# Vision-tower kernel: attention loop of the first stage in five turns of two tiles, last stage ordered tile by tile

## What was changed

In the first attention loop a turn now handles two tiles. The scores of a pair fill one bank of PSUM (512 columns), the four transposes of a pair another, and every ScalarE and VectorE instruction of the loop covers twice the columns, except the row statistics, still one per tile. A one-column exponent is put ahead of the loop, so that the table of the exponent is loaded there. The residual rows are written in five calls inside the loop, from the third turn on. The buffers of the scores and of the transposed probabilities move to memory that is free by then.

In the last stage each engine's order is written anew, with beats, thread rows, transposes, copies and mix by the tile and not by the pair, and first and second expert layers mixed differently. The two routing calls cover eight and two tiles. The mixing shift, one row, was added to each tile by a product of `first` (a single row of ones) and `shift_row`; now one set of products writes it to all 128 rows, and GpSimd adds it to the rows of `x1`. The exponent's table is loaded right after the last square root. The measuring of thread norms is a call of its own, which no longer waits for the statistics right behind them.

```diff
-    def prime(t):
-        if t >= 2:
-            act.wait_ge(S["sub"], t - 1)
-        n = 0 if t < 4 else 1 if t < 8 else 2
-        act.wait_ge(s_in[n], 64)
-        nc.scalar.copy(ps[:, t % 2, 0:HJ].rearrange("p (n j) -> p n j", n=HEADS), bds[:, t, :].rearrange("p (j n) -> p n j", n=HEADS)).then_inc(S["bias"], 1)
-
+    def prime(q):
+        if q >= 2:
+            act.wait_ge(S["sub"], q - 1)
+        act.wait_ge(s_in[q // 2], 64)
+        nc.scalar.copy(ps[:, q % 2, :].rearrange("p (w n j) -> p w n j", w=2, n=HEADS),
+                       bds[:, 2 * q:2 * q + 2, :].rearrange("p w (j n) -> p w n j", n=HEADS)).then_inc(S["bias"], 1)
+
+    nc.scalar.activation(idle[:], ident[:, 0:1], ACT.Exp)
     act.wait_ge(S["primed"], 1)
     prime(0)
     prime(1)
     act.wait_ge(S["off2"], 4)
-    residual(range(0, TILES))
-    for t in range(TILES + 4):
-        if t < TILES:
+    for t in range(PAIRS + 4):
+        if t < PAIRS:
             act.wait_ge(S["sub"], t + 1)
             if t >= 2:
                 act.wait_ge(S["pt"], t - 1)
             nc.scalar.activation(pr[:, t % 2, :], sc[:, t % 2, :], ACT.Exp, scale=float(DH) ** -0.5).then_inc(S["e"], 1)
-        if t + 2 < TILES:
+        if t + 2 < PAIRS:
             prime(t + 2)
-        if t == 0:
-            act.wait_ge(S["ewo"], 16)
-            nc.scalar.activation(ew.wo_lo[:].rearrange("p e o -> p (e o)"), wo.rearrange("p e o -> p (e o)"), ACT.Abs, accum_out=asum[:, 2:3]).then_inc(S["asum"], 1)
-        if t == 5:
-            act.wait_ge(S["scale_o"], 2)
-            nc.scalar.activation(ew.wo_hi[:], wo, ACT.Copy, scale=scale[:, 5:6]).then_inc(S["wohi"], 1)
         u = t - 1
-        if 0 <= u < TILES:
+        if 0 <= u < PAIRS:
             act.wait_ge(S["pt"], u + 1)
             if u >= 2:
                 act.wait_ge(S["pv"], u - 1)
-            nc.scalar.copy(pt[:, u % 2, :], ps[:, 2 + u % 2, 0:2 * P]).then_inc(S["pt_sb"], 1)
+            nc.scalar.copy(pt[:, u % 2, :], ps[:, 2 + u % 2, :]).then_inc(S["pt_sb"], 1)
+        if 2 <= t < 7:
+            residual(range(2 * t - 4, 2 * t - 2))
+        if t == 2:
+            act.wait_ge(S["ewo"], 16)
+            nc.scalar.activation(ew.wo_lo[:].rearrange("p e o -> p (e o)"), wo.rearrange("p e o -> p (e o)"), ACT.Abs, accum_out=asum[:, 2:3]).then_inc(S["asum"], 1)
+        if t == 4:
+            act.wait_ge(S["scale_o"], 2)
+            nc.scalar.activation(ew.wo_hi[:], wo, ACT.Copy, scale=scale[:, 5:6]).then_inc(S["wohi"], 1)
         u = t - 3
-        if 0 <= u < TILES:
+        if 0 <= u < PAIRS:
             act.wait_ge(S["avt"], u + 1)
             if u >= 2:
                 act.wait_ge(S["wo"], u - 1)
-            nc.scalar.copy(avt[:, u % 2, :], ps[:, 6, 0:P]).then_inc(S["avt_sb"], 1)
+            nc.scalar.copy(avt[:, u % 2, :], ps[:, 6, 0:2 * P]).then_inc(S["avt_sb"], 1)
...
-    for t in range(TILES + 4):
-        if t < TILES:
+    for t in range(PAIRS + 4):
+        if t < PAIRS:
             v.wait_ge(S["ac"], t + 1)
             if t >= 2:
                 v.wait_ge(S["e"], t - 1)
-            scores = ps[:, t % 2, 0:HJ].rearrange("p (n j) -> p n j", n=HEADS)
+            scores = ps[:, t % 2, :].rearrange("p (n j) -> p n j", j=IMGS)
             c.chain(S["mx"], nc.vector.tensor_reduce(mx[:, t % 2, :], scores, AX_X, ALU.max))
-            nc.vector.tensor_tensor(sc[:, t % 2, :].rearrange("p (n j) -> p n j", n=HEADS), scores, mx[:, t % 2, :].unsqueeze(2).to_broadcast([P, HEADS, IMGS]), ALU.subtract).then_inc(S["sub"], 1)
+            nc.vector.tensor_tensor(sc[:, t % 2, :].rearrange("p (n j) -> p n j", j=IMGS), scores, mx[:, t % 2, :].unsqueeze(2).to_broadcast([P, 2 * HEADS, IMGS]), ALU.subtract).then_inc(S["sub"], 1)
         u = t - 2
-        if 0 <= u < TILES:
+        if 0 <= u < PAIRS:
             v.wait_ge(S["pv"], u + 1)
             if u >= 2:
                 v.wait_ge(S["avt"], u - 1)
-            out = ps[:, 4 + u % 2, 0:2 * VW].rearrange("p (h c) -> p h c", h=2)
+            out = ps[:, 4 + u % 2, 0:4 * VW].rearrange("p (h c) -> p h c", h=4)
             c.chain(S["den"], nc.vector.reciprocal(rden[:, u % 2, :, :], out[:, :, 4 * DH:VW]))
-            nc.vector.tensor_tensor(av[:, u % 2, :].rearrange("p (h n d) -> p h n d", h=2, n=4), out[:, :, 0:4 * DH].rearrange("p h (n d) -> p h n d", n=4),
-                                    rden[:, u % 2, :, :].unsqueeze(3).to_broadcast([P, 2, 4, DH]), ALU.mult).then_inc(S["av"], 1)
+            nc.vector.tensor_tensor(av[:, u % 2, :].rearrange("p (h n d) -> p h n d", h=4, n=4), out[:, :, 0:4 * DH].rearrange("p h (n d) -> p h n d", n=4),
+                                    rden[:, u % 2, :, :].unsqueeze(3).to_broadcast([P, 4, 4, DH]), ALU.mult).then_inc(S["av"], 1)
         u = t - 4
-        if 0 <= u < TILES:
+        if 0 <= u < PAIRS:
             v.wait_ge(S["wo"], u + 1)
-            v.wait_ge(S["resid"], u + 1)
-            nc.vector.tensor_tensor(resid[:, u, :], ps[:, 7, 0:P], resid[:, u, :], ALU.add).then_inc(S["ao"], 1)
+            v.wait_ge(S["resid"], 2 * u + 2)
+            nc.vector.tensor_tensor(resid[:, 2 * u:2 * u + 2, :], ps[:, 7, 0:2 * P].rearrange("p (w d) -> p w d", w=2), resid[:, 2 * u:2 * u + 2, :], ALU.add).then_inc(S["ao"], 1)
             v.wait_ge(S["ao"], u + 1)
-            nc.vector.bn_stats(row_sums[:, u, :], resid[:, u, :])
+            for w in range(2 * u, 2 * u + 2):
+                nc.vector.bn_stats(row_sums[:, w, :], resid[:, w, :])
         if t == 3:
             output_scale()
-        if t == 8:
+        if t == 5:
...
-    ROUTES = (range(0, 6), range(6, TILES))
+    ROUTES = (range(0, 8), range(8, TILES))
...
+    def with_shift(p):
+        pool.wait_ge(S["shift_sb"], 1)
+        at = slice(2 * p, 2 * p + 2)
+        nc.gpsimd.tensor_tensor(xe[:, p * PAIR:(p + 1) * PAIR].rearrange("p (t d) -> p t d", d=D), x1[:, at, :],
+                                shift_row[:].unsqueeze(1).to_broadcast([P, 2, D]), ALU.add).then_inc(F["shifted"], 1)
+
+    def finish(p):
+        at = slice(2 * p, 2 * p + 2)
+        pool.wait_ge(s_mn, 2 * p + 2)
         nc.gpsimd.tensor_tensor(mixed[:, at, :], mixed[:, at, :], bn_rows[:, 0, :].unsqueeze(1).to_broadcast([P, 2, D]), ALU.mult).then_inc(F["scaled"], 1)
         pool.wait_ge(F["scaled"], p + 1)
         nc.gpsimd.tensor_tensor(resid[:, at, :], resid[:, at, :], mixed[:, at, :], ALU.add).then_inc(F["fin"], 1)
 
+    for n in range(0, 5):
+        with_shift(n)
+    for n in range(0, 5):
+        finish(n)
...
-            nc.tensor.matmul(mix_out(t), ident[:], x1[:, t, :], start=True, stop=False)
-            nc.tensor.matmul(mix_out(t), first[:], shift_row[:], start=False, stop=False)
-            pe.wait_ge(S["tht_sb"], t + 1)
-            for k in range(K):
-                last = nc.tensor.matmul(mix_out(t), tht[:, k, t * P:(t + 1) * P], wm[:, k, :], start=False, stop=(k == K - 1))
+        nc.tensor.matmul(mix_out(t), ident[:], xe[:, t * P:(t + 1) * P], start=True, stop=False)
+        pe.wait_ge(S["wm"], 1)
+        pe.wait_ge(S["tht_sb"], t + 1)
+        for k in range(K):
+            last = nc.tensor.matmul(mix_out(t), tht[:, k, t * P:(t + 1) * P], wm[:, k, :], start=False, stop=(k == K - 1))
         last.then_inc(S["mix"], 1)
...
```

More of the change, by code:

```diff
@@ L285, in front_stage @@
         tw, twx = small[:, 0:3 * 256], small[:, 3 * 256:6 * 256]
[L286 removed]
+        pr = small[:, 0:4 * HJ].rearrange("p (u c) -> p u c", u=2)
         emask = st.sb("emask", [P, PATCH])
@@ L684, in _ @@
             for b in range(2):
-                last = nc.tensor.matmul(ps[:, b, 0:HJ], ident[:], rexp[:].rearrange("p j n -> p (j n)"), start=True, stop=False, skip_group_check=True)
+                for w in range(2):
+                    last = nc.tensor.matmul(ps[:, b, w * HJ:(w + 1) * HJ], ident[:], rexp[:].rearrange("p j n -> p (j n)"), start=(w == 0), stop=False, skip_group_check=True)
             last.then_inc(S["primed"], 1)
@@ L703, in _ @@
                         pe.wait_ge(S["pt_sb"], u - 1)
-                    for half in range(2):
-                        last = nc.tensor.transpose(ps[:, 2 + u % 2, half * P:half * P + P], pr[:, u % 2, half * P:half * P + P], ident[:])
+                    for part in range(4):
+                        last = nc.tensor.transpose(ps[:, 2 + u % 2, part * P:part * P + P], pr[:, u % 2, part * P:part * P + P], ident[:])
                     last.then_inc(S["pt"], 1)
                 u = t - 2
-                if 0 <= u < TILES:
+                if 0 <= u < PAIRS:
                     pe.wait_ge(S["pt_sb"], u + 1)
@@ L721, in _ @@
                         pe.wait_ge(S["avt_sb"], u)
-                    nc.tensor.transpose(ps[:, 6, 0:P], av[:, u % 2, :], ident[:]).then_inc(S["avt"], 1)
+                    for w in range(2):
+                        last = nc.tensor.transpose(ps[:, 6, w * P:(w + 1) * P], av[:, u % 2, w * P:(w + 1) * P], ident[:])
+                    last.then_inc(S["avt"], 1)
                 u = t - 4
```

(100 more changed lines are left out.)

379 lines of the change are left out of this document (203 added, 176 removed).

## What the kernel has to compute

```python
# layer 0: tokens, then attention over the images with relative positions (8 heads of 16),
# scores = (q + r_w_bias) @ k.T + rel_shift((q + r_r_bias) @ r.T), softmax, @ v, @ Wo,
# x = x + attention(layer_norm(x)); then a mixture of 8 LSTM experts
# layer 1: four threads (k = 0..3), each a GRU plus a windowed attention ao
beat   = concat(g, ao) @ w_beat[k].T            # per thread
th     = layer_norm(x + beat) * norm_g[k] + norm_b[k]
mixed  = layer_norm(x + concat(th) @ w_mix.T) * bn_g + bn_b
x      = x + mixed
# layer 1: mixture of 8 experts and a shared one
xn     = layer_norm(x)
logits = xn @ gate_w.T                          # softmax, the best 2 kept and renormed
y      = sum_e comb[e] * (relu(xn @ w1[e] + b1[e]) @ w2[e] + b2[e])
out    = x + y + relu(xn @ sw1 + sb1) @ sw2 + sb2
```

## The kernel as it stood

| what | value |
|---|---|
| median of three runs | 640.57 us |
| the profiled execution: its time, its span | 642.97 us, 641.2 us |
| mean granted TensorE clock | 0.936 of full speed |
| TensorE busy over the span | 560.6 us (87%) |
| VectorE busy | 474.3 us (74%) |
| ScalarE busy | 414.1 us (65%) |
| first attention loop, first maximum to last residual sum | 89.1 to 115.8 us |
| last stage, first beat product to the end | 531.5 to 641.2 us |

### Its profile

One profiled execution on the slowest core, in us unless ns is written; L12 is line 12 of the kernel. 1 busy time (PEld: TensorE's weight loads), 2 busy tenths in 40 slices (PEclk: granted clock), 3 DMA queues, 4 the chain that ended last, 5 costly groups with the idle time before them and its releaser, 6 DMA issues. The chain is left out here.

```text
span 641.2 us, 25147 instructions
## 1 busy us (share of the span) xinstructions
PE 560.6 (87%) x10842; PEld 501.3 (78%) x10842; DVE 474.3 (74%) x1413; ACT 414.1 (65%) x760; POOL 31.1 (5%) x54
## 2 busy tenths in 40 slices
PE   2697768659999999999999897899999999975897
PEld 2465524549999999999999676789999888974786
DVE  2348878778999888888888798667777767653367
ACT  3173686368788888888887722467777774695440
POOL 0000000020100000000000000001011010011000
PEclk9998759669999999999999999799999999988799
DMA  9900410401111111111111300200000002000000
GB/s 211 328 12 2 148 55 2 100 4 50 39 48 47 39 47 47 47 47 47 38 47 49 116 3 1 65 2 4 4 4 3 3 4 76 2 1 1 1 17 22
DMA packets 37151, 28.58 MB, mean 45 GB/s; under 512 B 3728, under 2 KB 34113, under 8 KB 37089
## 3 DMA queue, kind: packets, MB, share of 16 engines
q1 hardware_dynamic: 35734, 26.79, 14.5%
q10 hardware_dynamic: 1354, 0.92, 0.7%
HBM read 16.01 MB, written 1.96 MB: 28 GB/s over the span
## 5 line engine op out<-in xcount | busy, mean ns | idle before, releaser
L1209 PE MATMUL moe_ps<-moe_xm,expert_halves 128*128 128x74 f16 x3072 | 120.1, 200 | 7.1 <-DVE moe_xm L1367 7.0
L1209 PEld LDWEIGHTS moe_ps<-moe_xm,expert_halves 128*128 128x128 f16 x3072 | 113.2, 99 | 8.2 <-DVE moe_xm L1367 6.5
L1296 ACT ACTIVATE moe_gates<-moe_ps,expert_scale 128x1184 f32<-128x1184 f32 x64 | 79.9, 1249 | 17.1 <-PE moe_ps L1223 16.4
L1217 PE MATMUL moe_ps<-moe_state,expert_halves 128*128 128x74 f16 x1984 | 76.9, 196 | 0.0
L1007 ACT COPY moe_ps<-expert_bias 128x1184 f32<-128x1184 f32 x64 | 73.5, 1149 | 2.1
L1217 PEld LDWEIGHTS moe_ps<-moe_state,expert_halves 128*128 128x128 f16 x1984 | 70.8, 97 | 0.0
L1376 DVE SCALAR_TENSOR_TENSOR moe_terms<-moe_gates 128x592 f32<-128x592 f32 x64 | 49.6, 774 | 6.7 <-ACT moe_gates L1296 1.8
L1223 PE MATMUL moe_ps<-moe_state,expert_halves 128*128 128x74 f16 x992 | 43.7, 196 | 0.0
L1385 DVE SCALAR_TENSOR_TENSOR moe_hf<-moe_gates 128x296 f32<-128x296 f32 x64 | 29.9, 468 | 17.7 <-ACT moe_gates L1304 17.7
L1304 ACT ACTIVATE moe_gates<-moe_gates 128x296 f32<-128x296 f32 x64 | 29.2, 457 | 14.2 <-DVE moe_gates L1379 14.2
L1223 PEld LDWEIGHTS moe_ps<-moe_state,expert_halves 128*128 128x128 f16 x992 | 37.5, 97 | 0.0
(11 more groups left out here) (395 smaller groups left out, 1289.4 us busy)
## 6 DMA issues: line engine op xcount, KB each, us to landing
hs<-moe_state SPq DMA_DIRECT2D x32, 148.0 KB, 2.2
moe_later<-moe_state SPq DMA_DIRECT2D x32, 148.0 KB, 2.2
front_region<-in_x_dram SPq DMA_DIRECT2D x6, 576.0 KB, 12.2
gates_f<-in_L_ffn_Wi_dram SPq DMA_DIRECT2D x1, 2048.0 KB, 21.1
gates_f<-in_L_ffn_Wh_dram SPq DMA_DIRECT2D x1, 2048.0 KB, 21.8
rel_pos_scores<-front_second SPq DMA_DIRECT2D x2, 528.0 KB, 3.4
front_second<-rel_pos_scores SPq DMA_DIRECT2D x8, 128.0 KB, 2.7
tail_w<-in_L_ffn_w_dram SPq DMA_DIRECT2D x2, 512.0 KB, 4.4
```

Source lines behind the costliest of these rows:

```text
L1209: last = nc.tensor.matmul(dst, wgt[0][:, ex, q, :], rhs[k], start=False, stop=False, skip_group_check=True)
L1217: nc.tensor.matmul(dst, wgt[1][:, ex, q, :], state[:, 1 - s, 0, ex, :], start=False, stop=False, skip_group_check=True)
L1296: nc.scalar.activation(gates[:, g, :, 0:G, :].rearrange("p e q n -> p e (q n)"), ps[:, g * EG:(g + 1) * EG, 0:G * N], ACT.Tanh, scale=scal ...
```

## Measured

New time over old: 0.9652, so faster.

The kernel takes 618.57 us (median of four runs, 616.6 to 619.75) against 640.47 us for the kernel before on the same chip. The ratio is 0.9652, with a 95% interval of 0.9621 to 0.9683: 21.9 us less. The predicted time was 627.5 us with a range of 617 to 637 us, so the direction and the range held, the range by 1.6 us only, and the gain was forecast too small, 13 us.

A forecast was written before the change was run, and what follows sets the result against it. The prediction took the attention loop and last stage as held by no single engine, the last stage by latency between engines. Gains 3 + 6 + 2 + 3 - 1 = 13 us gave 627.5 us, range 617 to 637 us.

The forecast's parts named there:

- The attention loop: First attention loop: maxima in turns of two tiles, longer drain, earlier exponent table; 3 us gained.
- the loop's entry: Start of the attention loop: the earlier table was included in the 3 us gained there, without a size of its own.
- A turn of two tiles: Attention loop, VectorE's maxima: 2.34 us a tile before, about 4 us for two tiles; five turns end near 105 us.
- the drain: Attention loop, work behind the last maxima: grows from 5.6 to some 8 us because its steps are longer.
- twice the columns: VectorE instructions of the attention loop: doubling the columns costs about half as much again, not twice.
- TensorE's waits: Last stage, three stretches with 11.8 us of TensorE idle: work by the tile fills about half, 6 us gained.
- The clock: Last stage: granted clock noted as falling to 0.84 in the idle stretches; no gain counted for it.
- The shift products: Last stage: these products go, 4.1 us busy but overlapping; about 2 us gained.
- The end: VectorE's 80 expert sums: first layers moved earlier or between, and shorter groups of sums, give back 3 us.
- the later routing: Last stage: the first routing call waits for eight tiles and not six; charged with 1 us.
- 13.7 us of VectorE's waits for second layers: End of last stage: 13.7 us of waiting placed within the sums, spread from 603.8 to 637.6 us.
- The routing of eight tiles: Slower case, last stage: sums start some 5 us later than 603.8 us; time 645 us; slower given 0.06.

## Review

### Why the prediction was right, and where it was too small

**The main cause.** The kernel became 21.9 us faster mainly because TensorE, with the new written orders, hardly waits in the last stage any more, and so no longer falls to half clock (1.2 GHz) there. Of the stage's 109.7 us before, TensorE stood idle 13.6 us ahead of its last product, and the half clock behind these waits added 6.2 us; of the 91.1 us after, 3.0 us and nothing. That is 16.8 of the 18.6 us that the stage lost; 1.7 us is work that is gone. VectorE (64.7 and 65.3 us busy) and ScalarE (54.9 and 55.9 us) do as much as before.

**The attention loop, forecast 3 us, measured 4 us in its place.** From the copy of the expert bias to the first transpose of the next stage it is 29.5 us instead of 33.5 us; in the kernel before with the new loop alone it is 29.6 us, and that kernel was 2 us faster as a whole (0.2 to 3.9 us). That the residual rows and the table would move the loop's entry did not show: from that copy to the first maximum it is 3.6 us before and 3.8 us after. The two terms behind the sum were both off, in opposite directions, so that 3 us came out close by luck. A turn of two tiles was put at 4 us and took 2.7 us (maxima from 86.2 to 97.1 us in four steps); the drain was put at 8 us and took 11.4 us (97.1 to 108.5 us). That twice the columns cost half as much again was about right, if somewhat low for the wide ones: the subtraction took 0.42 us for 256 columns and 0.69 us for 512, the residual sum 0.28 us for 128 and 0.42 us for 256. The Trainium skill, in "VectorE: DVE Perf Modes", section "The TRN2 errata", says that instructions which read SBUF pay a fixed extra cost each, so that many small tiles pay it many times; the residual sum, which reads PSUM and SBUF, agrees in that 0.28 and 0.42 us leave 0.14 us that does not grow with the columns. That the reading of SBUF is the reason no run here shows: the subtraction, whose scores come from PSUM, leaves 0.15 us by the same working.

**TensorE's waits, forecast 6 us, measured 10.6 us.** The prediction took three stretches of 10 us in the last stage with 11.8 us of TensorE's idle time and let work by the tile fill half of it. Over the whole stage the idle time was 13.6 us and the new order left 3.0 us.

**The clock, forecast nothing, measured 6.2 us.** This is the step that failed. The prediction named the granted clock of 0.84 in the same sentence as the idle time, and then counted the idle time alone. Each of the three long waits of the kernel before was followed by 3 to 6.5 us at 1.2 GHz, where three first layers (products of 256 columns) took 2.90 us and not 1.30 us; since TensorE counts as fully busy then, no column of idle time shows it. With 24 useless products in these three waits and the old orders otherwise kept, no work was left at half clock, and the stage took 104.9 us instead of 109.7 us and the kernel 634.33 us against 639.18 us, so the cost was real and its own. The Trainium skill, "TensorE: Matmul & The Clock Gate", Part 1, says that the clock gate has two levels, 1.2 and 2.4 GHz, and that activity releases it; the traces agree: apart from the stretches of 1 us in which it changes, these show 0.50 or 1.00, in the last stage 0.50 only behind waits and behind the last product, and 1.00 came back while TensorE was fully busy (0.50 from 569 to 570 us, 0.96 in the next 1 us).

**The shift products, forecast 2 us, measured 1.3 us.** With them put back into the kernel after, TensorE's work grew by 2.3 us and the stage by 1.3 us; the rest went into waits.

**The end, forecast 3 us less 1 us for the later routing.** VectorE's sums over the experts ran from 603.8 to 637.6 us before (33.8 us) and from 579.5 to 610.9 us after (31.4 us): 2.4 us. These 2.4 us lie inside TensorE's account above and do not come on top of it. The prediction misread a row here: it put all 13.7 us of VectorE's waits for second layers among the sums, and 8.7 us of them lie ahead of the first sum, 5.1 us among them. So it missed that the sums began late, and why. The shares, the weights of the chosen experts, were ready from 595.0 us on, and the first sum waited until 603.8 us for second layers that stood behind first layers in TensorE's order, which themselves waited and ran at half clock. The routing of eight tiles did not hold the sums back: the shares came 55.8 us into the stage and not 63.5 us, and the sums began 0.3 us later. What that routing costs by itself no run shows. Counted this way, 7.7 of the stage's 18.6 us lie ahead of the shares, 8.5 us between them and the first sum, and 2.4 us in the sums. Moving only the first four passes of second layers forward in the kernel before made it 633.8 us against 639.18 us, and the stage 5.7 us shorter (104.0 us).

**What the remainder needs.** No single piece was found that carries it. With the second layers moved forward, though three first layers and a pair's logits further back than in the kernel of 104.0 us, and VectorE's last input norm ahead of the routing, the last input row came 6.3 us earlier than in the kernel before, but the shares only 0.2 us, and the stage took 105.5 us. With the last thread sums ahead as well it took 104.8 us; TensorE was idle 10.7 and 10.9 us. With the tiles of TensorE and ScalarE in the kernel after put back into pairs the stage took 96.1 us, 5.0 us more, and the shares came 5.0 us later, so the grain is about a quarter. The other 13.6 us of the stage's gain come with the orders of all engines changed together, of which the early second layers show 5.7 us in the old order. How the rest divides between TensorE's order for the threads, the later interleaving and the exponent's table, whose load of 1.28 us lay in the longest wait before and not on the chain after, was not tried.

### What to carry to other kernels

Where a stage is bound by waits between engines, account for TensorE over the whole stage in three parts, full-clock work, time added by the half clock, and idle time, and take the clock behind a wait as part of that wait's price: here 13.6 us of waits brought 6.2 us more. Then look for work that is ready but stands, in the same engine's written order, behind work that is not. One such block moved took 5.7 us off the stage here, and even useless products in the waits 4.8 us; but VectorE's and ScalarE's orders improved while TensorE's stayed left it nearly where it was (105.5 and 104.8 us).

### What the runs showed of the hardware that was not expected

Useless work made a kernel faster: 24 products of 256 columns more, 0.45 us each, and 4.6 us less time by the ratio.

In the kernel before, TensorE was without a product from 561.7 to 564.5 us and busy for 0.49 and 0.16 us in the two stretches of 1 us to 566 us, and then ran at 1.2 GHz for some 3.5 us. Its waits of 2.8 and 5.5 us later were followed by 3 and 6.5 us at 1.2 GHz.

The LSTM stage, in code that no kernel changes, took 283.0 to 283.9 us from its first to the next stage's first normed rows in seven profiles and 286.6 to 287.1 us in three, all three with the new attention loop ahead of it (two others with that loop took 283.8 and 283.7 us). In the long ones TensorE's longest wait for VectorE's masked rows at the start of that stage was 6.2 to 6.5 us instead of 4.6 us. What decides it is open.
